# The first attention item's scores and softmax moved into the last feed-forward position

## The diff under test

Two units are made after position 3 (K, Q) and after position 4 (Q+1, Q+2), Q+3 after position 5 and V after position 6; only two units are left between the phases. Item 0's high and low queries and keys are made after position 6. In position 7 TensorE computes item 0's scores behind the gate product; the row maxima, exponentials and the first normalisation stand in that position too. The last pair's mean, root, normalisation and turning move from between the phases into items 1 and 2, its hand-on into item 3. PSUM banks are reassigned to fit, and the dequantisation of the first output weights is spread differently. The diff, cut:

```diff
@@ -63,15 +63,19 @@
 
 
 
-EARLY = {3: [K], 4: [Q, Q + 1], 5: [Q + 2], 6: [Q + 3]}
-FIRST = [V, UNITS + K, UNITS + Q]
+EARLY = {3: [K, Q], 4: [Q + 1, Q + 2], 5: [Q + 3], 6: [V]}
+FIRST = [UNITS + K, UNITS + Q]
 FIRST_UNITS = [n for p in sorted(EARLY) for n in EARLY[p]] + FIRST
...
@@ -85,25 +89,29 @@
         last[bank] = x
 
     for p in sorted(EARLY):
-        for n in EARLY[p]:
-            for c, bank in enumerate((RING, GE, HT, RING)):
+        for k, n in enumerate(EARLY[p]):
+            for c, bank in enumerate(((GE, XT + 1)[k], HT, RING, XT)):
                 put((n, c), bank)
-    ring = itertools.cycle((HT, RING, GE))
+    free = itertools.cycle((HT, GE, RING, Y0, Y1))
     for n in FIRST:
         for c in range(DC):
-            put((n, c), next(ring))
+            put((n, c), next(free))
+    ring = itertools.cycle((HT, GE, RING))
     for i in range(ITEMS):
         for k, n in enumerate(units_of(i)):
             if n is not None:
                 for c in range(DC):
                     if (k, c) in LENT:
-                        plan[n, c], before[n, c] = LENT[k, c], None
+                        plan[n, c], before[n, c] = LENT[k, c], last.get(LENT[k, c]) if i == 0 else None
                     else:
                         put((n, c), next(ring))
-            if i == k == 0:
+            if (i, k) == (0, 1):
                 put((None, 0), next(ring))
         if i % 2 and i + 1 < ITEMS:
             put((None, i // 2 + 1), next(ring))
+        if i == LAST_TURNED:
+            for t in range(2):
+                put(("tile", t), next(ring))
     return plan, before
 
 
...
@@ -424,11 +435,14 @@
             def early_read(phase, p, c):
 
                 if phase == 0 and p in EARLY:
...
@@ -443,9 +457,13 @@
                 if phase == 1 and first:
                     pe.wait_ge(fl_done, FPIECES)
                 gate_lora(phase, p)
+                if (phase, p) == (0, PAIRS - 1):
+                    for t in range(HALVES):
+                        scores(0, t)
                 early = DC if phase == 1 else 2 * DC
                 if ahead:
                     pe.wait_ge(xh_done, n + 1)
+                    early_read(phase, p - 1, 3)
                     mm = transposes(xt_ps, xh[phase], range(early))
                     if early == 2 * DC:
                         mm.then_inc(xt_done, 1)
...
@@ -472,7 +490,9 @@
                     pe.wait_ge(xh2_done, p)
                     if p > 1:
                         handed(pe, 2 * p - 3)
-                    tile_transposes(xt2_ps, 0)
+                    if not ahead:
+                        early_read(phase, p - 1, 2)
+                    tile_transposes(xt2_ps if ahead else ring_ps, 0)
                 if phase == 0 and first:
                     pe.wait_ge(wl_done, FPIECES)
                 pe.wait_ge(htl_done, n)
...
@@ -511,8 +529,15 @@
                 pe.wait_ge(conv_done, OF_KIND["q", g, u] + 1)
                 if g == 0:
                     handed(pe, 4 * duo + 3)
+                for p in EARLY:
+                    if n in EARLY[p]:
+                        pe.wait_ge(fxl_done, min(p + 2, PAIRS))
                 for c in range(DC):
-                    if BANK[n, c] in (Y0, Y1, S0):
+                    if n in FIRST and BANK[n, c] == RING:
+                        handed(pe, 2 * PAIRS - 3)
+                    if n in FIRST and BANK[n, c] in (Y0, Y1):
+                        pe.wait_ge(upd_done, PAIRS)
+                    if i is not None and BANK[n, c] in (Y0, Y1, S0):
                         lent_free(n, c, i)
                     bank_free(pe, (n, c))
                     to = bank_of((n, c))
...
@@ -533,7 +558,10 @@
                 pe.wait_ge(rope_done, ROPED * (j + 1))
                 if i == 0:
                     pe.wait_ge(fxl_done, PAIRS)
-                    handed(pe, 2 * PAIRS - 3)
+                    if t == 0:
+                        early_read(0, PAIRS - 2, 3)
+                    else:
+                        handed(pe, 2 * PAIRS - 5)
                 elif t == 0:
                     pe.wait_ge(ptl_done[0], i)
                 else:
...
@@ -601,12 +629,12 @@
                     out_project(i - 1, 0)
                 if a is not None:
                     unit(a, i)
-                if i == 0:
-                    value_transposes(0)
                 if i:
                     out_project(i - 1, 1)
                 if b is not None:
                     unit(b, i)
+                if i == 0:
+                    value_transposes(0)
...
@@ -617,6 +645,11 @@
                         scores(i + 1, t)
                 if i % 2 and i + 1 < ITEMS:
                     value_transposes(i // 2 + 1)
+                if i == LAST_TURNED:
+                    pe.wait_ge(xh2_done, PAIRS)
+                    for t in range(2):
+                        bank_free(pe, ("tile", t))
+                        tile_transposes(bank_of(("tile", t)), t, xh2[1])
 
             pe.wait_ge(first_in, 16 * NDMA_FIRST)
             first_transposes(0)
...
@@ -626,12 +659,6 @@
                     unit(n)
             for n in FIRST:
                 unit(n)
-            for t in range(HALVES):
-                scores(0, t)
-            pe.wait_ge(xh2_done, PAIRS)
-            pe.wait_ge(upd_done, PAIRS)
-            for t in range(2):
-                tile_transposes(y_ps[t], t)
             for i in range(ITEMS):
...
-                    act.wait_ge(gap_done, n)
-                    act.activation(egap[:, :], gap[:, :], ACT.Exp).then_inc(egap_done, 1)
+                act.wait_ge(gap_done, n)
+                act.activation(egap[:, :], gap[:, :], ACT.Exp).then_inc(egap_done, 1)
                 if ahead or behind:
                     act.wait_ge(nmr_done, c + 1)
                 if behind:
                     act.wait_ge(xt2_done, 2 * p - 2)
-                    norm(p - 1, xh2, 2, xh2_done)
-                if not last:
-                    act.wait_ge(ht_done, n)
-                    split_hi(hT_hi, ht_ps[0:KC, :], hth_done)
-                    if p <= PAIRS - 2:
-                        act.wait_ge(base_done, n)
-                        act.wait_ge(xt_done, n + 1)
-                        split_hi(fx_hi[phase], xt_ps, fxh_done)
-                if behind and not last:
-                    hand_on(2 * p - 2, xt2_ps)
+                    norm(p - 1, xh2[0], 2, xh2_done)
+                over = (phase, p) == (0, PAIRS - 1)
+                act.wait_ge(ht_done, n)
+                split_hi(hT_hi, ht_ps[0:KC, :], hth_done)
+                if over:
+                    exps(0, 0, range(REP))
+                if p <= PAIRS - 2:
+                    act.wait_ge(base_done, n)
+                    act.wait_ge(xt_done, n + 1)
+                    split_hi(fx_hi[phase], xt_ps, fxh_done)
+                if behind:
+                    hand_on(2 * p - 2, ring_ps if over else xt2_ps)
+                if over:
+                    normalise(0, 0, range(REP))
+                    exps(0, 1, range(REP))
                 if ahead:
                     norm(p + 2, xh[phase], 0, xh_done)
-                if behind and not last:
-                    hand_on(2 * p - 1, xt2_ps)
+                if behind:
+                    hand_on(2 * p - 1, ring_ps if over else xt2_ps)
 
             def ffn_hi(f):
                 act.wait_ge(f_in[f], 16)
...
@@ -762,26 +792,30 @@
             def item(i):
                 a, b, c = units_of(i)
                 last = i + 1 == ITEMS
-                exps(i, 0, range(REP))
-                if i == 0:
-                    for t in range(2):
-                        hand_on(2 * PAIRS - 2 + t, y_ps[t])
-                if i and i % 2 == 0:
-                    values_hi(i // 2)
-                exps(i, 1, range(REP))
+                if i:
+                    if i == LAST_TURNED + 1:
+                        act.wait_ge(xt2_done, 2 * PAIRS)
+                    exps(i, 0, range(REP))
+                    if i % 2 == 0:
+                        values_hi(i // 2)
+                    if i == LAST_TURNED + 1:
+                        for t in range(2):
+                            hand_on(2 * PAIRS - 2 + t, bank_of(("tile", t)))
+                    exps(i, 1, range(REP))
                 if a is not None:
                     first_chunk(a)
-                if i == 0:
-                    values_hi(0)
-                normalise(i, 0, range(REP))
-                normalise(i, 1, range(0, 2))
+                if i:
+                    normalise(i, 0, range(REP))
+                    normalise(i, 1, range(0, 2))
                 if not last:
                     scored_hi(i + 1)
                 if b is not None:
                     first_chunk(b)
-                normalise(i, 1, range(2, REP))
-                if i == 0:
-                    for h in range(RAWS, REP):
+                if i:
+                    normalise(i, 1, range(2, REP))
+                else:
+                    values_hi(0)
```

(150 more changed lines are left out.)

## The computation

```python
x = x + 0.5 * ffn(layernorm(x))            # base + gated LoRA, 28 experts, top 2
x = x + attn(layernorm(x))                 # below
x = x + 0.5 * ffn(layernorm(x))

def attn(h):                               # 8 sequences of 256 tokens
    q, k, v = h @ dq(q_codes), h @ dq(k_codes), h @ dq(v_codes)   # (codes - 8) * scales
    q, k = rope(q), rope(k)                # 32 query heads over 8 key heads, head size 128
    p = softmax(q @ k.T * 128 ** -0.5 + causal_mask)
    return (p @ v) @ dq(o_codes)
```

## Where the time went without the edit

| what | before |
|---|---|
| time, median of three | 1352.71 us |
| profiled execution: time / span | 1352.32 / 1350.5 us |
| TensorE busy | 1307.4 us (97%) |
| VectorE busy | 1118.9 us (83%) |
| ScalarE busy | 918.8 us (68%) |
| GpSimd busy | 803.3 us (59%) |
| share of TensorE in the chain that ended last | 90% |

### Its profile

The page is one execution under the profiler, slowest core; times in us unless marked ns, Lnnn a source line. Parts: engine busy times, 40 slices in busy tenths (PEclk is TensorE's granted clock), DMA queues, the critical chain, the costliest instruction groups (busy, mean ns, idle before and its releaser), DMA issues.

```text
span 1350.5 us, 21489 instructions
## 1 busy us (share of the span) xinstructions
PE 1307.4 (97%) x7040; PEld 1112.4 (82%) x7040; DVE 1118.9 (83%) x2038; ACT 918.8 (68%) x2464; POOL 803.3 (59%) x652
## 2 busy tenths in 40 slices
PE   6989799999999999999999999999999999998998
PEld 5867578888888888888888888888888888887887
DVE  6667789888988898889888988898889888885664
ACT  4555467777777777777777777777777777776441
POOL 0013287776777677767776777677767776870000
PEclk9999889999999999999999999999999999999999
DMA  7011122322232223222222232223222222210011
GB/s 241 16 32 48 31 57 70 80 63 54 71 79 63 56 70 79 63 56 71 79 63 56 71 79 63 56 71 79 63 56 71 79 63 56 71 48 0 32 48 47
DMA packets 49582, 86.05 MB, mean 64 GB/s; under 512 B 7616, under 2 KB 8512, under 8 KB 49472
## 3 DMA queue, kind: packets, MB, share of 16 engines
q1 hardware_dynamic: 49472, 84.68, 23.3%
HBM read 38.52 MB, written 4.19 MB: 32 GB/s over the span
## 4 chain that ended last, share of the span: by engine, by line
PE 90%; DVE 6%; ACT 2%; issue 1%; DMA 0%; SPq 0%; DVEq 0%; ACTq 0%
PE ps L408 18%; PE ps L409 17%; PE ps L410 17%; PE ps L519 13%; PE ps L520 12%; PE ps L544 4%; PE ps L567 4%; PE ps L560 2%; DVE bn L844 1%; PE ps L528 1%; DVE qT L992 1%; PE ps L414 1%; PE ps L463 1%; DVE x L952 1%; DMA x<-x_in 0%
## 5 line engine op out<-in xcount | busy, mean ns | idle before, releaser
L992 DVE SCALAR_TENSOR_TENSOR qT<-ps,qks,qT 128x512 f32<-128x512 f32 x384 | 287.2, 748 | 48.2 <-ACT qT L733 20.1
L519 PE MATMUL ps<-xT_hi,codes 128*128 128x512 f32 x768 | 309.9, 403 | 10.0 <-ACT kT L733 3.1
L520 PE MATMUL ps<-xT_lo,codes 128*128 128x512 f32 x768 | 302.5, 394 | 0.0
L740 ACT ACTIVATE probs<-ps,nmax 128x128 f32<-128x128 f32 (+1 forms) x512 | 209.3, 425 | 117.0 <-DVE nmax L1019 117.0
L1138 POOL TENSOR_TENSOR qT<-qT,cosq 128x512 f32<-128x512 f32 x128 | 165.7, 1295 | 111.6 <-DMA swap<-qT 70.2
L408 PE MATMUL ps<-w_hi,oT_hi 128*128 128x512 f32 (+1 forms) x544 | 215.9, 397 | 2.8 <-DVE oT_lo L878 2.8
L409 PE MATMUL ps<-w_hi,oT_lo 128*128 128x512 f32 (+1 forms) x544 | 212.4, 390 | 0.0
L410 PE MATMUL ps<-w_lo,oT_hi 128*128 128x512 f32 (+1 forms) x544 | 212.1, 390 | 0.0
L648 ACT ACTIVATE oT_hi<-ps 128x512 fp32r<-128x512 f32 (+1 forms) x144 | 86.2, 598 | 165.7 <-PE ps L410 128.1
L750 ACT ACTIVATE probs<-probs,rinv 128x128 f32<-128x128 f32 (+1 forms) x512 | 191.4, 467 | 0.0
L519 PEld LDWEIGHTS ps<-xT_hi,codes 128*128 128x128 f32 x768 | 145.8, 190 | 44.2 <-issue 6.7
(11 more groups left out here) (107 smaller groups left out, 2922.3 us busy)
## 6 DMA issues: line engine op xcount, KB each, us to landing
swap<-qT SPq DMA_DIRECT2D x256, 128.0 KB, 2.3
raw<-qkv_codes SPq DMA_DIRECT2D x48, 256.0 KB, 3.4
swap<-kT SPq DMA_DIRECT2D x64, 128.0 KB, 2.3
raw<-o_codes SPq DMA_DIRECT2D x32, 256.0 KB, 2.9
scl<-o_scales SPq DMA_DIRECT2D x32, 256.0 KB, 3.3
out<-x SPq DMA_DIRECT2D x8, 512.0 KB, 2.8
x<-x_in SPq DMA_DIRECT2D x1, 2560.0 KB, 13.6
qT<-f_weights SPq DMA_DIRECT2D x8, 256.0 KB, 6.0
```

Of the source, the lines that this page charges most:

```text
L519: pe.matmul(to, codes[:, u, c, :], xT_hi[:, duo, c, :], start=True, stop=False, skip_group_check=True)
L520: pe.matmul(to, codes[:, u, c, :], xT_lo[:, duo, c, :], start=False, stop=True, skip_group_check=True).then_inc(p_done, 1)
L740: mm = act.activation(probs[:, at:at + w], s_ps[:, at:at + w], ACT.Exp, bias=nmax[:, t, h:h + 1], accum_out=rsum[:, t, h:h + 1])
L992: dve.scalar_tensor_tensor(out=to, in0=bank_of((n, c)), scalar=scale_of(n, c), in1=to, op0=ALU.mult, op1=ALU.add).then_inc(ev_done, 1)
```

## On the chip

New time over old: 1.0041, so close to no change.

The change made the kernel slower: 1357.37 us (median of five runs, 1356.61 to 1359.37) against 1352.71 us, a ratio of 1.0041 with a 95% interval of 1.0025 to 1.0057 (it is taken over all the runs; the two medians alone give 1.0034). (One execution of the kernel before, at 2656.55 us, is left out of the comparison.) The forecast was 1343.8 us.

What follows compares the result with a forecast made beforehand. TensorE bounds the kernel, 97% busy. Of 15.6 us idle and low clock, less 2 (ScalarE), 2.5 (GpSimd), 0.7 (scattered evictions) and 1.5 (low clock), 8.9 us is gained: 1352.7 - 8.9 = 1343.8 us, between 1339.5 and 1349.0.

Steps and rivals of the forecast that it cites:

- What bounds the stretch: Last feed-forward position to item 0's value products: 9.9 us of TensorE waits plus 5.7 us of low clock, 15.6 us recoverable.
- ScalarE in position 7: Exponentials, normalisations and hand-ons in one line; a bank of the first unit waits for the second hand-on, 2 us.
- GpSimd before item 1: Before item 1's second scores, 15 us of GpSimd work from about 156 us makes TensorE wait a new 2.5 us.
- The last pair's work in full items: The last pair's transposes only move into full items, whose order has other work beside them; no TensorE work added.
- The low clock: Lower TensorE clock behind the new waits, 1.5 us, the least certain term; 5.7 us behind the old idle stretches.
- The way to the other side: Softmax in position 7 delays its LoRA product and update; engines start item 0 late, low clock: 1357 us; slower 0.07.

## Review

### Why the prediction was wrong

**The main cause.** The kernel is slower because GpSimd, before it made the low queries and keys of item 0, still waited for the gates of position 7. That wait had stood in front of a rotation; the change left the loop over the early units as it was and put V, which isn't rotated, in the last of them. TensorE needs the low parts ahead of position 7's base product and stood still for 7.8 us, and its granted clock was 0.50 for the 3.1 us after. With this wait alone taken out the kernel took 1346.0 us, against 1351.7 us of the kernel before on the same chip: 5.7 us less than before instead of 4.7 us more (1357.4 against 1352.7 us). In the trace the stretch from item 0's first scores to item 1's fell from 39.96 to 29.94 us.

**What bounds the stretch.** The prediction put 15.6 us on the path, 9.9 us of TensorE's waits and 5.7 us of low clock behind them. The waits were read rightly: TensorE's 9.9 us of waits between the last position and item 0's value products did all go (a new one of 0.9 us came in position 6), and from item 4 on the pace is that of before.

**The step that failed** is that position 7's scores had no term in the sum. The forecast priced ScalarE in position 7 and GpSimd before item 1, and said nothing of when GpSimd makes item 0's low parts. What they are made from, the last rotation and the high parts, was done by 134.5 us; only the wait in GpSimd's own program held them until 145.6 us, and it shows in the kernel's text: the table of early units is also the list of what GpSimd waits for. The 10.0 us by which the stretch fell belonged in the sum, 7.8 us of wait and 2.2 us more, which the low clock behind it can account for; 1343.8 + 10.0 = 1353.8 us would have been its result. The 1.0 us by which the wait before item 1's second scores was longer than forecast and the 2.2 us in item 2 (both below) are of the size of what is then left to 1357.4.

**ScalarE in position 7**: a wait of 2 us for the second hand-on was forecast, and 1.9 us were measured, in the changed kernel and in every variant. This was right.

**GpSimd before item 1**: a wait of 2.5 us was forecast; it was 3.5 us. GpSimd's work there, put at 15 us, took 15.9 us (165.4 to 181.3 us). The mechanism was right, but it was taken for a wait at one place. GpSimd works almost without a gap from the first weight split to the last rotation of job 1, 165.4 to 193.0 us, and that end is what items 1 and 2 wait for, through whichever engine asks first. With item 1's low split put ahead on GpSimd, the 3.5 us became 6.1 us at item 1's transposes (ScalarE held by rotated keys and queries); with ScalarE's order changed as well, they became a late dequantisation behind a swap DMA. Neither gained time: 1348.9 and 1347.5 us, with the gate wait gone, against 1346.0 us without them. Leaving out most of four low weight parts, and with them GpSimd work, halved the 6.1 us wait, and the kernel took 1345.9 us. Item 1 takes 24.2 us in the changed kernel, 23 to 25 us with these orders and 16.6 us before.

**The last pair's work in full items** was forecast as free. For the transposes that holds: they take 1.0 us in item 3 and no longer take it ahead of item 1. Item 2, where VectorE's root steps stand ahead of the low parts of the probabilities, takes 2.2 us longer than before (19.3 against 17.1 us). That these steps are the reason is not shown: with the last pair's VectorE work done later item 2 fell by 0.3 us only, and a new wait of 3.6 us in item 3 brought the time to 1361.0 us.

**The low clock** was put at 1.5 us behind the new waits, against 5.7 us before. Three windows of the changed kernel at 0.50, 0.64 and 0.66 are worth 3.09 x 0.50 + 4.75 x 0.36 + 8.48 x 0.34 = 6.1 us, so none of the 5.7 us was recovered. This follows from the first error: with the gate wait taken out 1.7 us of low clock were left, close to the forecast. Waits and low clock do not simply add up, though: 7.8 us and the first two windows' 3.2 us are 11.0 us, and the stretch fell by 10.0 us.

**The way to the other side** that the prediction named, 1357 us by the position's own softmax, has the right time by luck, for the wrong reason: with the softmax in position 7 and the GpSimd wait gone, TensorE has no wait over 0.3 us in position 7 itself.

Left open: the changed kernel minus that wait still gains 5.7 us and not the 8.9 us forecast. The 2.2 us in item 2, and in item 1 the wait for the low queries (1.0 us longer than forecast) and a new one of 1.5 us for normalised probabilities are of that size, but no run gives the time of each.

### What to carry to other kernels

When a table of work is rearranged, go through every engine's loop over it, also the loops that the diff does not touch, and ask of each wait what it now stands in front of: a wait whose work has moved away goes on holding whatever is next in that engine's order. And when an engine is busy without a gap up to the point that others need, moving one of its results forward only moves the wait; look for the end of its queue, not for the releaser that the waits name, and for the idle time in front of it (here 19.8 us on GpSimd before the first weight split; no run here tried to fill it).

### What the runs showed of the hardware

VectorE's small root steps, with two elements per partition, take 0.15 us in the median. In item 2 of the kernel after two of them took six to eight times as long; the VectorE and GpSimd timelines there:

```profile
208.84 0.89 DVE L900 TENSOR_TENSOR ln_t<-ln_r 128x2 f32<-128x2 f32 x1
209.76 1.22 DVE L903 TENSOR_TENSOR ln_s<-ln_t,ln_v 128x2 f32<-128x2 f32 x1
```

```profile
208.42 1.29 POOL L1203 TENSOR_TENSOR qT<-qT,swap 128x512 f32<-128x512 f32 x1
209.67 1.29 POOL L1210 TENSOR_TENSOR w_lo<-scl,w_hi 128x512 fp32r<-128x512 f32 x1
```

The first ends at 209.73 us and GpSimd's addition at 209.71; the second at 210.98 us and GpSimd's subtraction at 210.96. Each ends with the GpSimd operation that ran beside it. Both read two operands from SBUF. It happened again in the variant with the last pair's VectorE work done later: three such steps took 1.12, 1.22 and 1.17 us, and each ended 0.02 us after the GpSimd operation beside it. VectorE's dequantisation, which does too, takes 0.68 us with GpSimd idle and up to 1.74 us beside it. The Trainium skill, "GPSIMD Engine Reference", section 1, says that GpSimd's SBUF interfaces are shared with VectorE and that they contend with VectorE instructions that have two SBUF inputs; the trace agrees, with the numbers above.

What the clock did behind an idle stretch varied. After 7.8 us it was at 0.50 at once. After 3.5 us in the variant without the gate wait the first matmuls still ran at full speed (0.28 us for 128x256) and later ones took 0.41 us, while in the changed kernel they took 0.41 us from the second on. And the same wait of 1.9 us was followed by a window at 0.64 in the changed kernel and by no loss in that variant (1.00 from 150 to 160 us).
